# Two more weight chunks as float32r pairs, the first values in another PSUM bank, and an earlier load and scaling of the down weights

## The edit

- V0's product goes to a bank of `ps_a` and leaves the list `PROJ`, so that every later projection changes its bank.
- DN is loaded ahead of q7 instead of after o5, its scales ahead of that, and GpSimd scales it in the turn of q6 instead of after that of q7.
- p0 and p1 are split into float32r pairs, as are the attended rows that they are multiplied with. Their six block products of plain float32 become 18 of float32r. The split of the kernel KN stands later on ScalarE and VectorE.
- The gates get a semaphore of their own, so that GpSimd's weighing of A and B waits for them alone.

```diff
--- before.py
+++ after.py
@@ -54,7 +54,7 @@
 
 UNITS_SPLIT = (0, 1, 2, 3, 4, 5, 6)
 
-SECOND_SPLIT = ["KX", "r0", "VX", "r1", "r2", "r3"]
+SECOND_SPLIT = ["KX", "r0", "VX", "r1", "r2", "r3", "p0", "p1"]
 CHUNKS = [("K0", P, KE, E)]
 
 
@@ -64,9 +64,11 @@
 for _g in range(G0):
     _beside = [(SIDE[_g], P, KE, E)] if SIDE[_g] else []
     _query = [(f"q{_g}", P, KE, HPG * D0)]
+    if _g == G0 - 1:
+        CHUNKS += [("DN", P, INTER // P, E)]
     CHUNKS += _query + _beside if _g else _beside + _query
 CHUNKS += [("o4", P, KE, E)]
-CHUNKS += [("o5", P, KE, E), ("DN", P, INTER // P, E), ("o6", P, KE, E), ("GU", P, KE, 2 * INTER), ("o7", P, KE, E)]
+CHUNKS += [("o5", P, KE, E), ("o6", P, KE, E), ("GU", P, KE, 2 * INTER), ("o7", P, KE, E)]
 CHUNKS += [("KX", P, KE, G1 * D1), ("VX", P, KE, G1 * D1)]
 CHUNKS += [(f"r{_g}", P, KE, HPG * D1) for _g in range(G1)] + [("A", P, KE, E), ("B", P, KE, E)]
 CHUNKS += [(f"p{_g}", P, THIRDS, E) for _g in range(G1)] + [("KN", P, KE, E)]
@@ -75,7 +77,7 @@
 
 WHOLE = ["K0", "V0", "q0", "q1", "q2", "K1", "q3", "V1"] + [f"q{_g}" for _g in range(OUT_LAG, G0)]
 WHOLE += [f"o{_u}" for _u in range(G0) if _u not in UNITS_SPLIT]
-WHOLE += [f"p{_g}" for _g in range(G1)]
+WHOLE += [f"p{_g}" for _g in range(2, G1)]
 
 KEPT = ["KX", "VX"]
 RAWS = [n for n in NAMES if n not in KEPT]
@@ -88,7 +90,8 @@
 PARTS = [(n, h) for n in SPLIT for h in range(2)]
 
 KEYS_QUERIES = ["K0", "q0", "q1", "q2", "K1"] + [f"q{g}" for g in range(3, G0)]
-PROJ = [n for n in WHOLE if n[0] in "KVq"] + ["KX", "VX", "KL", "r0", "VL", "r1", "r2", "r3"]
+
+PROJ = [n for n in WHOLE if n[0] in "KVq" and n != "V0"] + ["KX", "VX", "KL", "r0", "VL", "r1", "r2", "r3"]
 TURNS = ["KX", "inter", "x2", "KL", "r0", "r1", "r2", "r3", "x3"]
 
 ROTATED = KEYS_QUERIES
...
@@ -246,10 +249,14 @@
             eng.wait_ge(s["w_lo"], halves_done(name, 1))
 
         def proj(name, cols=512):
+            if name == "V0":
+                return ps_a[:, 0, 0:cols]
             return ps_proj[:, PROJ.index(name) % 2, 0:cols]
 
         def proj_free(eng, name):
 
+            if name == "V0":
+                return
             n = PROJ.index(name)
             need(eng, taken[n % 2], n // 2)
 
@@ -261,6 +268,8 @@
 
         def proj_out(name):
 
+            if name == "V0":
+                return s["v0_taken"], 1
             n = PROJ.index(name)
             return taken[n % 2], n // 2 + 1
 
@@ -302,7 +311,7 @@
 
 
             n = E // 2 + (2 * RANK if m == 0 else 0)
-            return [t[:, m, 0:KE * n].rearrange("p (k n) -> p k n", k=KE) for t in (ring_h, ring_l)]
+            return [t[:, (len(SPLIT) + m) % RING_SLOTS, 0:KE * n].rearrange("p (k n) -> p k n", k=KE) for t in (ring_h, ring_l)]
 
         def kernel_place(eng, m):
 
@@ -349,11 +358,12 @@
                 if name == "q0":
                     for h in range(2):
                         sp.dma_start(mask_raw[64 * h:64 * h + 64, :], mask).then_inc(s["mask_loaded"], 16)
-                for part in {"o5": ["s_down"], "VX": ["inv_gate", "inv_up", "inv_inter", "s_gate_up"], "p3": ["bias"]}.get(name, []):
+                for part in {"o2": ["s_down"], "VX": ["inv_gate", "inv_up", "inv_inter", "s_gate_up"], "p3": ["bias"]}.get(name, []):
                     at, n = row_at(part)
                     sp.dma_start(row[part][:, :], rows[at:at + n].partition_broadcast(P)).then_inc(r_loaded[part], 16)
                 if name == "B":
-                    for dst, src in [(gates[:, :], gcol), (eyes[:, :], eye32), (be[RANK:2 * RANK, :], lbs),
+                    sp.dma_start(gates[:, :], gcol).then_inc(s["gates_loaded"], 16)
+                    for dst, src in [(eyes[:, :], eye32), (be[RANK:2 * RANK, :], lbs),
                                      (ae[:, :, RANK:2 * RANK], las.rearrange("p (k n) -> p k n", k=KE))]:
                         sp.dma_start(dst, src).then_inc(s["lora_loaded"], 16)
             for n, (_, cc) in enumerate(out_parts()):
@@ -501,16 +511,8 @@
             pe.wait_ge(s["at_taken"], u + 1)
             need(pe, s["at_taken_dve"], u - G0 + 1)
             if name in SPLIT:
-                wh, wl = parts(name)
-                for k in blocks:
-                    pe.wait_ge(s["w_lo"], halves_done(name, k // 2))
-                    pe.matmul(ps_y, at_h[:, u % 3, k, :], wh[:, k, :], start=False, stop=False)
-                    pe.matmul(ps_y, at_h[:, u % 3, k, :], wl[:, k, :], start=False, stop=False)
-                pe.wait_ge(s["at_lo"], u + 1)
-                for k in blocks:
-                    last = pe.matmul(ps_y, at_l[:, u % 3, k, :], wh[:, k, :], start=False, stop=u == G0 - 1 and k == n - 1)
-                if n - 1 in blocks:
-                    last.then_inc(s["ring_used"], 1)
+                pe_output_high(pe, u, blocks)
+                pe_output_low(pe, u, blocks)
                 return
             for k in blocks:
                 if k >= n:
@@ -521,6 +523,27 @@
             if n - 1 in blocks:
                 last.then_inc(s["raw_used"], 1)
 
+        def pe_output_high(pe, u, blocks):
+
+            name = out_weights(u)
+            wh, wl = parts(name)
+            pe.wait_ge(*((s["at_hi"], u - G0 + 1) if u >= G0 else (s["at_taken"], u + 1)))
+            for k in blocks:
+                pe.wait_ge(s["w_lo"], halves_done(name, k // 2))
+                pe.matmul(ps_y, at_h[:, u % 3, k, :], wh[:, k, :], start=False, stop=False)
+                pe.matmul(ps_y, at_h[:, u % 3, k, :], wl[:, k, :], start=False, stop=False)
+
+        def pe_output_low(pe, u, blocks):
+
+            name = out_weights(u)
+            wh, _ = parts(name)
+            n = SHAPE[name][1]
+            pe.wait_ge(s["at_lo"], u + 1 if u < G0 else len(UNITS_SPLIT) + u - G0 + 1)
+            for k in blocks:
+                last = pe.matmul(ps_y, at_l[:, u % 3, k, :], wh[:, k, :], start=False, stop=u == G0 - 1 and k == n - 1)
+            if n - 1 in blocks:
+                last.then_inc(s["ring_used"], 1)
+
         def pe_side(pe, i, h):
 
             if SIDE[i] == "V1":
...
@@ -701,16 +724,18 @@
             pe_turn_staged(pe, "r3", D1)
             pe_probsT(pe, G0 + 1)
 
-            pe_output(pe, G0, (0,))
+            pe_output_high(pe, G0, (0,))
             pe_scores(pe, G0 + 3)
-            pe_output(pe, G0, (1,))
+            pe_output_high(pe, G0, (1,))
             pe_attend(pe, G0 + 1)
-            pe_output(pe, G0, (2,))
+            pe_output_high(pe, G0, (2,))
+            pe_output_low(pe, G0, range(THIRDS))
             pe_probsT(pe, G0 + 2)
-            pe_output(pe, G0 + 1, (0, 1))
+            pe_output_high(pe, G0 + 1, (0, 1))
             pe_fold(pe, "A")
             pe_attend(pe, G0 + 2)
-            pe_output(pe, G0 + 1, (2,))
+            pe_output_high(pe, G0 + 1, (2,))
+            pe_output_low(pe, G0 + 1, range(THIRDS))
             pe_probsT(pe, G0 + 3)
             pe_output(pe, G0 + 2, (0, 1))
             pe_attend(pe, G0 + 3)
...
@@ -783,7 +808,7 @@
 
         def act_v0(act, i):
             act.wait_ge(*proj_ready(f"V{i}"))
-            act.activation(v[:, 512 * i:512 * i + 512], proj(f"V{i}"), ACT.Copy).then_inc(taken[PROJ.index(f"V{i}") % 2], 1)
+            act.activation(v[:, 512 * i:512 * i + 512], proj(f"V{i}"), ACT.Copy).then_inc(proj_out(f"V{i}")[0], 1)
 
         def act_qT(act, u):
             name, dim = f"r{u - G0}", D1
@@ -835,6 +860,12 @@
             for dst, src in attn_ends(u, 0):
                 last = act.activation(dst, src, ACT.Copy)
             last.then_inc(s["at_taken"], 1)
+
+        def act_rows_hi(act, u):
+
+            act.wait_ge(s["at_taken"], u + 1)
+            act.wait_ge(s["at_taken_dve"], u - G0 + 1)
+            act.activation(at_h[:, u % 3, 0:THIRDS, :], at[:, u % 2, 0:THIRDS, :], ACT.Copy).then_inc(s["at_hi"], 1)
 
         def act_k1T(act, name, src):
             act.wait_ge(s["turn_ready"], TURNS.index(name) + 1)
@@ -937,19 +968,25 @@
             act_hi(act, "r3", 1)
             act_exp(act, G0)
             act_qT(act, G0 + 1)
+            act_hi(act, "p0", 0)
+            act_hi(act, "p0", 1)
             act_pT(act, G0)
             act_qT(act, G0 + 2)
             act_exp(act, G0 + 1)
             act_attn(act, G0)
-            act_kernel_hi(act, 0)
+            act_rows_hi(act, G0)
+            act_hi(act, "p1", 0)
             act_qT(act, G0 + 3)
             act_pT(act, G0 + 1)
+            act_hi(act, "p1", 1)
             act_exp(act, G0 + 2)
-            act_kernel_hi(act, 1)
+            act_kernel_hi(act, 0)
             act_attn(act, G0 + 1)
+            act_rows_hi(act, G0 + 1)
             act_exp(act, G0 + 3, (0, 1))
             act_pT(act, G0 + 2)
             act_exp(act, G0 + 3, (2, 3))
+            act_kernel_hi(act, 1)
             act_attn(act, G0 + 2)
             act_factor_A(act)
             act_pT(act, G0 + 3)
@@ -1077,6 +1114,11 @@
             dve.wait_ge(s["at_taken"], u + 1)
```

(30 more changed lines are left out.)

## The program it belongs to

```python
x = x + attention0(layernorm(x), ctx)   # 32 heads of 128, 8 key groups, rotary, masked
x = x + ffn0(layernorm(x))              # int8-like quantised gate/up (512 -> 256) and down
x = x + attention1(layernorm(x), ctx)   # 16 heads of 96, 4 key groups; keys of ctx and of x
x = x + ffn1(layernorm(x))              # kernel 512x512 + bias, LoRA adapters chosen by gate
...
    inter = jnp.clip(inter, -SWIGLU_LIMIT, SWIGLU_LIMIT).astype(jnp.bfloat16)
    qi, si = _dynamic_quant(inter, inv_inter)
    out = _quant_gemm(qi, si, w_down, s_wdown)
...
    out = jnp.einsum('bkgqs,bksd->bkgqd', attn, v)
    out = out.reshape(b, H, q_len, HD).transpose(0, 2, 1, 3).reshape(b, q_len, H * HD)
    return out @ Wo.T
```

## Baseline

| | before |
|---|---|
| time, median of 3 (us) | 162.13 (161.28 to 181.36) |
| time of the profiled execution, span of its slowest core (us) | 162.21, 160.4 |
| busy: TensorE, VectorE, ScalarE, GpSimd | 93%, 63%, 48%, 35% |
| HBM read (MB) | 35.87 |
| first product of V0; first product of q0 (us from the start) | 15.48; 20.23 |
| end of the first layer's output products (us, about) | 97.5 |
| loads of r0 to r3 issued; A; B (us) | 79.03 to 87.70; 87.75; 94.47 |
| first low part of r1; first weighing of A by GpSimd (us) | 117.37; 113.20 |
| VectorE idle before the reciprocal of the second group, second layer | 2.25 us, until 130.55 |
| last output product done (us, about) | 150.4 |

### Its profile

How to read it: one execution, slowest core, us unless ns; L and a number is a source line. 1 busy time by engine, 2 the same in 40 slices (tenths; PEclk the granted TensorE clock), 3 DMA queues, 4 the chain that set the end, 5 groups by cost and what they waited for, 6 DMA issues and landing times.

```text
span 160.4 us, 2623 instructions; the slowest of 8 cores (158.1 to 160.4 us)
## 1 busy us (share of the span) xinstructions
PE 149.2 (93%) x909; PEld 118.9 (74%) x909; DVE 100.9 (63%) x181; ACT 76.6 (48%) x201; POOL 55.5 (35%) x51
## 2 busy tenths in 40 slices
PE   6959899999999999999988998899899999999893
PEld 6939299998769797979765744767799987564581
DVE  0240406677676777777799798699869746632453
ACT  3010200323474636363695992587289598753020
POOL 1130033341340404040494005000999589392010
DMA  2989899999999999999999999899707100000001
GB/s 66 230 239 369 221 374 300 327 339 339 320 312 364 296 356 310 243 326 327 342 287 312 353 278 331 282 305 303 264 3 212 55 0 4 0 0 0 0 0 65
DMA packets 13037, 36.30 MB, mean 226 GB/s; under 512 B 2336, under 2 KB 2848, under 8 KB 13024
## 3 DMA queue, kind: packets, MB, share of 16 engines
q1 hardware_dynamic: 12832, 35.74, 70.1%
q10 hardware_dynamic: 144, 0.26, 0.5%
q0 software_dynamic: 48, 0.13, 0.3%
HBM read 35.87 MB, written 0.26 MB: 225 GB/s over the span
## 4 chain that ended last, share of the span: by engine, by line
PE 67%; DVE 13%; issue 10%; DMA 4%; ACT 2%; POOL 2%; DVEq 0%; ACTq 0%; POOLq 0%
PE ps_proj L410 23%; PE ps_y L520 7%; PE ps_proj L374 4%; PE ps_a L491 4%; PE ps_s L458 4%; DMA pos_raw<-pos 4%; DVE ring_l L967 3%; PE ps_y L507 2%; PE ps_proj L388 2%; PE ps_proj L389 2%; PE ps_proj L393 2%; PE ps_y L508 2%; PE ps_y L511 2%; PE ps_p L474 2%; PE ps_t L421 1%
## 5 line engine op out<-in xcount | busy, mean ns | idle before, releaser
L967 DVE TENSOR_TENSOR ring_l<-raw,ring_h 128x1024 fp32r<-128x1024 f32 (+2 forms) x28 | 32.6, 1192 | 3.9 <-ACT ring_h L750 3.8
L410 PEld LDWEIGHTS ps_proj<-x_f,raw 128*128 128x128 f32 x256 | 29.8, 192 | 2.8 <-issue 2.5
L410 PE MATMUL ps_proj<-x_f,raw 128*128 128x128 f32 x256 | 31.0, 277 | 0.9 <-issue 0.9
L750 ACT ACTIVATE ring_h<-raw 128x1024 fp32r<-128x1024 f32 (+2 forms) x26 | 23.5, 950 | 0.0
L1263 POOL TENSOR_TENSOR qT<-staged,sines 128x512 f32<-128x512 f32 x8 | 10.2, 1279 | 38.2 <-DVE sines L1049 38.2
L804 ACT ACTIVATE sm<-sm,negmax 128x64 f32<-128x64 f32 x32 | 10.7, 336 | 24.5 <-DVE negmax L1069 24.5
L1046 DVE TENSOR_TENSOR staged<-ps_proj,ropeT 128x512 f32<-128x512 f32 x10 | 6.9, 692 | 19.0 <-PE ps_proj L410 11.7
L520 PE MATMUL ps_y<-raw,at 128*128 128x512 f32 x32 | 15.4, 598 | 0.0
L1277 POOL TENSOR_SCALAR raw<-raw,gates 128x512 f32<-128x512 f32 x8 | 14.3, 1799 | 0.0
L1049 DVE TENSOR_TENSOR sines<-ps_proj,ropeT 64x512 f32<-64x512 f32 x20 | 13.8, 688 | 0.3
L1294 POOL TENSOR_TENSOR sm<-sm,rinv 128x256 f32<-128x256 f32 (+1 forms) x12 | 9.9, 828 | 11.2 <-DVE rinv L1074 11.2
(11 more groups left out here) (181 smaller groups left out, 272.9 us busy)
## 6 DMA issues: line engine op xcount, KB each, us to landing
raw<-w_q SPq DMA_DIRECT2D x16, 512.0 KB, 17.6
raw<-w_o SPq DMA_DIRECT2D x16, 512.0 KB, 19.3
raw<-w_r SPq DMA_DIRECT2D x8, 384.0 KB, 15.2
raw<-w_V SPq DMA_DIRECT2D x4, 512.0 KB, 12.8
raw<-w_p SPq DMA_DIRECT2D x4, 512.0 KB, 9.1
raw<-w_K SPq DMA_DIRECT2D x4, 256.0 KB, 7.9
raw<-w_K SPq DMA_DIRECT2D x2, 512.0 KB, 14.8
raw<-w_GU SPq DMA_DIRECT2D x2, 512.0 KB, 18.3
```

The lines of the kernel that those rows point to most:

```text
L410: last = pe.matmul(proj(name)[:, i * P:i * P + P], w_[:, k, i * P:i * P + P], src[:, k, :], start=k == 0 and i == 0, stop=k == KE - 1 and ...
L750: act.activation(half(parts(name)[0], h), half(raw_view(name), h), ACT.Copy).then_inc(s["w_hi"], 1)
L967: return eng.tensor_tensor(dst, src, hi.bitcast(F32), ALU.subtract)
```

## On the chip

Slower: a run takes 2.4% more time than it did.

The changed kernel takes 166.41 us (median), against 161.85 us for the kernel before on the same chips: ratio 1.0236, 95% interval 1.0187 to 1.0286. It is slower by about 3.8 us. The forecast was 160.4 us, in a range of 158.8 to 161.9. Executions in which one die ran slower than the other (up to 179.18 us here, 181.36 us before) are left out of the ratio.

The account below looks back on a forecast made before the run. The prediction took TensorE, busy 93% of the span, to bound the kernel where the change acts. First values 0.9, down weights 0.3 and second-layer chunks 0.5 summed to 1.7 us saved, so 160.4 us, range 158.8 to 161.9.

Parts of the forecast that it names:

- The splits: Second-layer chunks: six plain blocks as float32r passes save 1.1 us of TensorE, probabilities come 0.6 us later; net 0.5 us.
- the first chunk's split: Second layer: VectorE's idle 2.25 us was to take most of the first chunk's split.
- The strongest way to the slower side: Last groups' softmax about 2 us late, first layer's last query 1 us late: about 163 us; slower by over 2%: 0.04.
- The gain of the passes: Second-layer chunks: plain block 0.87 us, three float32r passes 0.69 us; six blocks save 1.1 us of TensorE time.
- First values in another bank: Before the first query product: with V0 in the attended rows' bank, TensorE's 0.93 us wait goes; 0.9 us counted.
- Down weights ahead: First layer: GpSimd's scaling moves to about 72 us, saving about 0.9 us and giving back some 0.6; net 0.3 us.
- the later weights (r1 to r3, A and B): Their loads wait until near 94 us but are first wanted at about 113 to 117 us; nothing counted.

## Review

### Why the prediction was wrong

**The main cause.** The forecast was 160.4 us, 1.7 us less than before, and the kernel took 166.41 us against 161.85. Splitting two of the second layer's output chunks into float32r pairs made the kernel slower by itself: with the splits alone it took 2.54% longer (interval 2.0 to 3.1), and with everything but the splits 0.03% longer (interval -0.3 to +0.4). The gates' own semaphore stayed in both. The splits were forecast to gain 0.5 us, 1.1 us of TensorE's products less 0.6 us for probabilities that come later. They lengthen the stretch from the second norm to the fourth from 52.9 to 54.8 us on every core, and to 57.7 us on the cores whose TensorE clock then falls.

**The step that failed: added vector work was priced as if it ran alone.** The prediction found room for the first chunk's split in VectorE's idle time (2.25 us), and that was right: its low parts took 1.81 us and the reciprocal behind them still waited 0.51 us for ScalarE. For the second chunk it reckoned with ScalarE's rounding alone, and so with probabilities that come only 0.6 us later. It left out that VectorE's low parts of this chunk stand ahead of the third group's reciprocal and run beside GpSimd's sum of the adapter A. There they took 4.00 us, against 1.83 us behind the reciprocal, away from the sum, and 1.9 us in their old place with that sum cut to 8 columns. The reciprocal came about 1.6 us after its exponentials were ready, the probabilities and their transposition came late with it, and TensorE stood 1.68 us, which a kernel without this split does not. With the sum cut short the stretch took 53.2 us instead of 54.8, so 1.6 of the 1.9 us are this collision. Its size hangs on who meets whom: in the kernel before a low part of the kernel KN met the same sum and took 1.21 us, while GpSimd's addition took 2.25 us and TensorE did not wait. The prediction had the same effect before its eyes, in the first layer (two low parts at 3.77 us beside GpSimd's scaling, 2.42 us without), used it for the down weights, and did not ask the same question of the new work.

The Trainium skill ("SBUF — State Buffer", section "SBUF: two separate sides") says that VectorE and GpSimd share one pair of ports under an exclusive lock, and that a VectorE operation with two inputs in SBUF falls under it when GpSimd reads SBUF too. The trace agrees: a low part has two such inputs, and both engines lose, GpSimd's additions taking 1.59 and 2.16 us beside the low parts where such an addition takes 1.27 us alone.

**What was not in the sum at all: the clock.** The strongest way to the slower side that the prediction named was a softmax of the last groups late by about 2 us, together with 1 us lost in the first layer, for about 163 us; 4% went to a kernel slower by over 2%. The first of these delays came, the second did not, and the kernel took over 3 us more than those 163, for no term stood for the clock. After the 1.68 us wait, with TensorE busy 2.94 of 5 us, the granted clock fell to 0.50 (1.2 instead of 2.4 GHz) for the stretch of 140 to 145 us on three of the eight cores. That added 2.8 us there, more than the 2.4 us of new waits (1.68, 0.38 and 0.3). The metric is the slowest core, so it is enough that this befalls some. With eight products of the identity put into the wait, no core lost this clock, the stretch took 54.8 us on all eight, and the ratio was 1.0151 (interval 1.011 to 1.019), on another chip than the changed kernel's 1.0236 (1.019 to 1.029). The clock of the eight cores shows the cause better than these two ratios do. The Trainium skill ("TensorE: Matmul & The Clock Gate", section "What's actually happening") describes a gate with these two states, set by how busy TensorE has been; the trace agrees on the two levels. Why five cores with the same wait kept their clock is not settled by these runs.

**The gain of the passes: 1.1 us forecast, about 0.4 us found.** A plain block costs 0.86 to 0.87 us, and float32r passes in a row cost 0.23 us each; by that, six blocks would save 1.1 us. Even with the collision removed, the stretch is 0.3 us longer than before. New steps between the engines make TensorE wait: the attended rows now go from PSUM to SBUF, to their rounding on ScalarE and to VectorE before they are used (0.40 us), and GpSimd's sum of B comes later (0.31 us). These 0.7 us less the 0.3 us leave about 0.4 us that the passes gave back, and the changed kernel gives the same: 2.4 us of new waits, 1.9 us longer. The rest of the 1.1 us is not accounted for; it may lie in the first pass behind other products, which takes up to 0.42 us, and in waits too short to be named. With the low parts moved behind the reciprocal the first wait was gone and another of 1.13 us stood ahead of the chunk's products, 53.9 us in all: neither of the two places tried for them is free.

**First values in another bank: right on a core, absent in the time.** The forecast was 0.9 us, and the wait of 0.93 us ahead of the first query product is gone in the trace. But the time is that of the slowest core, and the slowest core is often one whose weights land late. Without the splits, seven cores had spans of 155.7 to 161.0 us and the eighth 162.6 us; its ScalarE had waited 2.9 us at one time for output weights. The weights do not come sooner because TensorE asks sooner. Where the weights are late, a wait for them takes the place of the wait for the bank. TensorE's waits for query weights, summed over the eight cores of one execution, are 3.5 us in the kernel before and 3.4 us with the splits alone, but 7.0 us in the changed kernel and 5.7 to 11.2 us in the four others that keep V0's new bank and the early down weights. So the average core of the kernel without the splits gained 0.9 us (159.0 against 159.9 us) and not the 1.8 us of both parts, and the slowest core gained nothing. Whether the bank or the new order of the loads makes these waits longer stays open, as no run has one without the other.

**Down weights ahead: right in direction, too small in size on a core.** Forecast was 0.3 us net, as the moved scaling would give back 0.6 of 0.9 us. Measured were 0.9 us, 69.9 to 69.0 us from the first scores to the second norm on undisturbed cores. The pair of low parts beside it grew from 2.42 to 3.49 us, as expected, but VectorE's idle time there took that up, and nothing was given back. TensorE missed none of the later weights (r1 to r3, A and B), as forecast. GpSimd waited up to 1.4 us for the gates that come behind them, which the stretch from the second norm on does not show. In the kernel's time this gain, too, is hidden by the core with the late loads: both parts together gave a ratio of 1.0003 where the prediction's terms for them, 1.2 us, would have given 0.993.

### What to carry to other kernels

Price every operation added to VectorE by who works beside it on GpSimd, and by what stands behind it in its own program: two subtractions that cost 1.9 us alone took 4.0 us here and held a softmax back by 1.6 us. Moving work from TensorE to the engines that feed it pays only while those have room ahead of the next thing TensorE waits for; a saving reckoned at 1.1 us of products brought 2.4 us of waiting. On eight cores a wait of 1.7 us in an otherwise dense stretch can cost more by the clock than by its length, and a gain that only the undisturbed cores have does not show in the time.

### What the runs showed of the hardware

- The same low part (float32 minus float32r, both from SBUF) took 1.22 us for 1024 elements and 0.69 us for 512 alone, and 4.00 us for the two beside two GpSimd additions over 128 x 512. Beside GpSimd's weighings (one input from SBUF) two such parts took 1.81 us, and it was the two weighings that took longer, 4.35 instead of 3.10 us.
- After one wait of 1.7 us and one of 0.4 us, two to five of eight cores ran a stretch of about 5 us or more at half the TensorE clock; the other cores, with the same waits to 0.03 us, kept it. Eight products that nobody reads, put into the longer wait, kept it on all, in four executions of four.
- Eight cores with the same program differ by up to 6.9 us in the end of their first layer (92.9 to 99.8 us without the splits), the last of them after waits for late weights of 3.1 us on ScalarE and 1.8 us on TensorE; from there to the fourth norm the cores of that execution agree within 0.1 us.
